# Fetching the table rows of the chosen tiles: one-hot products, or indirect DMAs from device memory

### What does this kernel compute?

```python
cluster_idx = jnp.argmax(cluster_gates, axis=-1)              # 8 clusters
...
sel_gates = jnp.take_along_axis(gates_by_cluster, cluster_idx[:, None, None], axis=1)[:, 0, :]
local_idx = jnp.argmax(sel_gates, axis=-1)
tile_idx = cluster_idx * TPC + local_idx                      # 0 to 63, per token
h = jax.nn.gelu(xf @ compress_w1 + compress_b1, approximate=False)
comp = jnp.tanh(h @ compress_w2 + compress_b2)
w1 = spline_w1[tile_idx]                                      # 2 x 16
b1 = spline_b1[tile_idx]                                      # 16
hh = jax.nn.relu(jnp.einsum('ni,nig->ng', comp, w1) + b1)
w2 = spline_w2[tile_idx]                                      # 16 x 1
b2 = spline_b2[tile_idx]                                      # 1
mag = jnp.einsum('ng,ngo->no', hh, w2) + b2
ffn_out = mag * directions[tile_idx] * output_scale[0]        # 128
y = xf + ffn_out                                              # then layer norm, silu
...
x = x + s * g                                                 # s: attention, g: silu of the above
```

### What was edited?

The table isn't loaded into SBUF but put together in device memory, in a tensor of 64 rows of 193 numbers, by five DMAs from device memory to device memory. VectorE forms the tile's number instead of the one-hot row. GpSimd waits for both and issues sixteen indirect DMAs, one for each token tile, each of which fetches 128 rows of 193 numbers into `picked`. The one-hot transposes, the table products and the copies of both are gone, and VectorE waits for the sixteen DMAs ahead of the spline.

```diff
+    rows_tab = nc.dram_tensor("rows_tab", (NTILES, TABW), F32, kind="Internal").ap()
...
-                             (table[:, TW1:TB1], L0_ffn_spline_w1.rearrange("t i g -> t (i g)")),
...
-                             (table[:, TDIR:TABW], L0_ffn_directions)):
...
+            for dst, src in ((rows_tab[:, TW1:TB1], L0_ffn_spline_w1.rearrange("t i g -> t (i g)")),
+                             (rows_tab[:, TB1:TW2], L0_ffn_spline_b1),
+                             (rows_tab[:, TW2:TB2], L0_ffn_spline_w2.rearrange("t g o -> t (g o)")),
+                             (rows_tab[:, TB2:TDIR], L0_ffn_spline_b2),
+                             (rows_tab[:, TDIR:TABW], L0_ffn_directions)):
+                sp.dma_start(dst, src, allow_slow_non_contiguous=True).then_inc(table_in, 16)
...
+            pool.wait_ge(table_in, 16 * 5)
+            pool.wait_ge(tile_ready, 1)
+            for t in range(NT):
+                pool.indirect_dma_start(picked[:, t, :], None, rows_tab, bass.IndirectOffsetOnAxis(ap=tile_idx[:, t:t + 1], axis=0))\
+                    .then_inc(picked_in, 16)
             for b in range(NB):
                 ts = slice(TB * b, TB * b + TB)
                 inv_sqrt(rstd[:, ts], mv[:, ts, 1], TB)
...
-            for i in range(8):
-                filled(act, f"pick{i}")
-                act.activation(picked[:, 2 * i:2 * i + 2, :], psum(f"pick{i}")[:, 0:2 * TABW].rearrange("p (a b) -> p a b", a=2),
-                               ACT.Copy).then_inc(bank_emptied[turn[f"pick{i}"][0]], 1)
...
-            def pick_rows():
-                pe.wait_ge(onehot_ready, 1)
-                for q in range(NQ):
-                    transposes(f"oneT{q}", [onehot[:, QT * q + i, :] for i in range(QT)])
...
-                        ins = pe.matmul(ob[:, TABW * k:TABW * k + TABW], oneT[:, P * t:P * t + P], table[:, :], start=True, stop=True)
-                    done(ins, name)
...
             scores(0, 1, two_components)
-            pick_rows()
             values(0, 1)
...
-            link(first_max(ohl[:, :, :], gate8[:, :, :]))
-            dve.tensor_tensor(onehot[:, :, :].rearrange("p t (c l) -> p t c l", c=NCL),
-                              bc(ohc[:, :, :].unsqueeze(3), [P, NT, NCL, TPC]),
-                              bc(ohl[:, :, :].unsqueeze(2), [P, NT, NCL, TPC]), ALU.mult).then_inc(onehot_ready, 1)
+            first_max(gate8[:, :, :], 0)
+            link(dve.tensor_scalar(row16[:, 2, :], row16[:, 2, :], -float(TPC), float(NTILES + TPC), ALU.mult, ALU.add))
+            dve.tensor_tensor(tile_idx[:, :], row16[:, 2, :], row16[:, 0, :], ALU.subtract).then_inc(tile_ready, 1)
...
-            for q in quarters:
-                filled(dve, f"oneT{q}")
-                dve.tensor_copy(oneT[:, QW * q:QW * q + QW], psum(f"oneT{q}")[0:NTILES, :]).then_inc(bank_emptied[q % 2], 1)
...
-            for i in (6, 7):
-                moved(dve, f"pick{i}")
+            dve.wait_ge(picked_in, 16 * NT)
             dve.wait_ge(comp_ready, 1)
```

More of the change, by code:

```diff
@@ L121, in kernel_program @@
         comp = sb("comp", [P, NT, 2])
-        table = sb("table", [NTILES, TABW])
         gamma = sb("gamma", [P, D])
@@ L128, in kernel_program @@
         oneT_room = sb("oneT_room", [P, N])
-        oneT = oneT_room[0:NTILES, :]
         cal_b = oneT_room[:, 0:NT * 8 * 7].rearrange("p (t a b) -> p t a b", t=NT, a=8)
-        onehot = sb("onehot", [P, NT, NTILES])
         sel8 = sb("sel8", [P, NT, 8])
@@ L134, in kernel_program @@
         ohc = sb("ohc", [P, NT, 8])
-        ohl = sb("ohl", [P, NT, 8])
+        tile_idx = sb("tile_idx", [P, NT], U32)
         cal_a = sb("cal_a", [P, NT, 8, 8])
@@ L228, in kernel_program @@
         cal_exp = sem("cal_exp")
-        onehot_ready = sem("onehot_ready")
+        table_in = sem("table_in")
+        tile_ready = sem("tile_ready")
+        picked_in = sem("picked_in")
         yhat_ready = sem("yhat_ready")
@@ L263, in kernel_program @@
         turns = {
-            0: ["xnT0", "xnT2", "oneT0", "oneT2"] + [f"S1.{h}.{j}" for h in range(2) for j in (2, 6)] + ["xn2T0", "xn2T2", "QT0", "vrep0.1", "vrep0.3", "b1T", "QT1", "vrep1.1", "vrep1.3",
+            0: ["xnT0", "xnT2"] + [f"S1.{h}.{j}" for h in range(2) for j in (2, 6)] + ["xn2T0", "xn2T2", "QT0", "vrep0.1", "vrep0.3", "b1T", "QT1", "vrep1.1", "vrep1.3",
                 "QT2", "vrep2.1", "vrep2.3", "QT3", "eo0", "eo1", "vrep3.1", "vrep3.3", "eo2", "eo3"],
-            1: ["xnT1", "xnT3", "pT0", "pT2", "wT", "oneT1", "oneT3"] + [f"S1.{h}.{j}" for h in range(2) for j in (3, 7)] + ["xn2T1", "xn2T3", "KT0", "KT1", "vtok3", "KT2",
+            1: ["xnT1", "xnT3", "pT0", "pT2", "wT"] + [f"S1.{h}.{j}" for h in range(2) for j in (3, 7)] + ["xn2T1", "xn2T3", "KT0", "KT1", "vtok3", "KT2",
                 "xgT0", "h0", "h2", "KT3", "h4", "h6", "s2_1"],
-            6: ["sc0", "sc2", "h0_0", "h0_2", "comp"] + [f"pick{i}" for i in range(0, NT // 2, 2)]
+            6: ["sc0", "sc2", "h0_0", "h0_2", "comp"]
                + ["ktok1.1", "vrep0.0", "vrep0.2", "cum", "vrep1.0", "vrep1.2", "idxT0", "idx", "vrep2.0", "vrep2.2", "xgT1", "h1", "h3", "gn0",
                   "vrep3.0", "vrep3.2", "h5", "h7", "s2_0"],
-            7: ["sigT", "sc1", "sc3", "h0_1", "h0_3"] + [f"pick{i}" for i in range(1, NT // 2, 2)]
+            7: ["sigT", "sc1", "sc3", "h0_1", "h0_3"]
                + ["vtok0", "ktok1.0", "tot", "y0", "vtok2", "idxT1", "y1", "y2", "y3"],
@@ L323, in _ @@
                              (gamma[:, :], L0_ffn_norm_gamma.partition_broadcast(P)),
-                             (beta[:, :], L0_ffn_norm_beta.partition_broadcast(P)),
-                             (table[:, TW1:TB1], L0_ffn_spline_w1.rearrange("t i g -> t (i g)")),
-                             (table[:, TB1:TW2], L0_ffn_spline_b1),
-                             (table[:, TW2:TB2], L0_ffn_spline_w2.rearrange("t g o -> t (g o)")),
-                             (table[:, TB2:TDIR], L0_ffn_spline_b2),
-                             (table[:, TDIR:TABW], L0_ffn_directions)):
-                sp.dma_start(dst, src).then_inc(ffn_in, 16)
+                             (beta[:, :], L0_ffn_norm_beta.partition_broadcast(P))):
+                sp.dma_start(dst, src).then_inc(ffn_in, 16)
+            for dst, src in ((rows_tab[:, TW1:TB1], L0_ffn_spline_w1.rearrange("t i g -> t (i g)")),
[4 more added lines that the diff above has]
+                sp.dma_start(dst, src, allow_slow_non_contiguous=True).then_inc(table_in, 16)
             for j, w in enumerate((L1_attn_W_q, L1_attn_W_k, L1_attn_W_v, L1_attn_W_o)):
@@ L736, in _ @@
             values(0, 0)
-            pe.wait_ge(ffn_in, 16 * 10)
+            pe.wait_ge(ffn_in, 16 * 5)
             def two_components(j):
@@ L1088, in calibrate, with first_max, first_mask @@
                 link(dve.tensor_tensor(gate8[:, :, :].rearrange("p a b -> p (a b)"), rows(1), rows(3), ALU.add))
-            def first_max(out8, values):
-                link(dve.tensor_reduce(row16[:, 0, :], values, AX.X, ALU.max))
-                link(dve.tensor_tensor(r3(4), values, bc(row16[:, 0, :].unsqueeze(2), [P, NT, 8]), ALU.is_equal))
+            def first_max(values, row):
+                link(dve.tensor_reduce(row16[:, row, :], values, AX.X, ALU.max))
+                link(dve.tensor_tensor(r3(4), values, bc(row16[:, row, :].unsqueeze(2), [P, NT, 8]), ALU.is_equal))
                 link(dve.tensor_tensor(r3(4), r3(4), bc(K("rev").unsqueeze(1), [P, NT, 8]), ALU.mult))
-                link(dve.tensor_reduce(row16[:, 0, :], r3(4), AX.X, ALU.max))
-                return dve.tensor_tensor(out8, r3(4), bc(row16[:, 0, :].unsqueeze(2), [P, NT, 8]), ALU.is_equal)
+                link(dve.tensor_reduce(row16[:, row, :], r3(4), AX.X, ALU.max))
+            def first_mask(out8, row):
+                return dve.tensor_tensor(out8, r3(4), bc(row16[:, row, :].unsqueeze(2), [P, NT, 8]), ALU.is_equal)
             calibrate(0)
-            link(first_max(ohc[:, :, :], gate8[:, :, :]))
+            first_max(gate8[:, :, :], 2)
+            link(first_mask(ohc[:, :, :], 2))
             link(dve.tensor_tensor(cal_a[:, :, :, :], sc[:, :, 0:NTILES].rearrange("p t (c l) -> p t c l", c=NCL),
@@ L1211, in _ @@
             dve.wait_ge(lg_ready, 1)
-            first_max(ohc[:, :, :], r3(0)).then_inc(exp_mask_ready, 1)
+            first_max(r3(0), 0)
+            first_mask(ohc[:, :, :], 0).then_inc(exp_mask_ready, 1)
             def chunk_product(b, c):
```

### Where does the old version spend its time?

How to read it: one execution, slowest core, us unless ns; L and a number is a source line. 1 busy time by engine, 2 the same in 40 slices (tenths; PEclk the granted TensorE clock), 3 DMA queues, 4 the chain that set the end, 5 groups by cost and what they waited for, 6 DMA issues and landing times.

```text
span 231.5 us, 6124 instructions
## 1 busy us (share of the span) xinstructions
PE 189.4 (82%) x2594; PEld 154.7 (67%) x2594; DVE 160.9 (69%) x454; ACT 93.3 (40%) x162; POOL 66.1 (29%) x74
## 2 busy tenths in 40 slices
PE   0288989999999999439699879898979769999742
PEld 0187324965798479439578758784869649999741
DVE  3785799897879647995878795992720767737175
ACT  2252987345342992135338044123603295313100
POOL 2348481900000595442530000001740002504210
PEclk9999999999999999958979997999999999999975
DMA  5849800000000019011110000000110000000246
GB/s 128 296 111 282 261 0 0 4 0 3 0 0 4 0 29 333 3 45 45 48 45 6 3 0 0 6 3 0 34 31 3 3 0 8 24 6 16 67 132 181
DMA packets 16314, 12.51 MB, mean 54 GB/s; under 512 B 2480, under 2 KB 13776, under 8 KB 16160
## 3 DMA queue, kind: packets, MB, share of 16 engines
q1 hardware_dynamic: 15216, 11.42, 16.4%
q0 software_dynamic: 512, 0.66, 1.1%
q10 hardware_dynamic: 560, 0.05, 0.2%
HBM read 8.65 MB, written 3.47 MB: 52 GB/s over the span
## 4 chain that ended last, share of the span: by engine, by line
PE 56%; DVE 22%; ACT 6%; POOL 6%; issue 6%; DMA 2%; SPq 0%; DVEq 0%; POOLq 0%; ACTq 0%
PE bank L814 7%; PE bank L706 6%; PE bank L853 5%; PE bank L830 5%; PE bank L924 3%; PE bank L651 3%; PE bank L801 3%; PE bank L640 3%; PE bank L686 3%; DMA x<-in_L_attn_x 2%; PE bank L916 2%; POOL rstd L383 2%; PE bank L808 2%; PE bank L720 2%; PE bank L851 2%
## 5 line engine op out<-in xcount | busy, mean ns | idle before, releaser
L706 PE MATMUL bank<-xn,ebuf 128*128 128x129 f32 x256 | 31.6, 287 | 6.7 <-ACT s L509 6.7
L706 PEld LDWEIGHTS bank<-xn,ebuf 128*128 128x128 f32 x256 | 31.1, 202 | 7.3 <-ACT s L509 6.9
L502 ACT ACTIVATE ebuf<-bank,nlse 128x512 f32<-128x512 f32 x32 | 21.2, 687 | 6.9 <-PE bank L693 5.0
L814 PE MATMUL bank<-sc,cst 128*128 128x128 f32 x128 | 19.1, 302 | 2.0 <-DVE cal_a L1234 2.0
L434 POOL DMA_INDIRECT ebuf<-rows_xn,idx_load x8 | 7.5, 940 | 45.5 <-DVE idx_store L1310 43.4
L814 PEld LDWEIGHTS bank<-sc,cst 128*128 128x128 f32 x128 | 16.9, 207 | 3.4 <-DVE cal_a L1234 2.2
L441 POOL DMA_INDIRECT rows_g<-ebuf,idx_store x8 | 7.5, 935 | 35.1 <-ACT ebuf L593 33.3
L382 POOL TENSOR_SCALAR veps<-mv 128x4 f32<-128x4 f32 (+1 forms) x10 | 2.9, 292 | 49.7 <-DVE mv L1017 44.1
L560 ACT ACTIVATE oneT_room<-bank 128x512 f32<-128x512 f32 x4 | 2.4, 599 | 30.1 <-PE bank L853 30.1
L640 PE MATMUL bank<-cst,xn 128*128 128x128 f32 x36 | 7.4, 349 | 8.1 <-DVE xn L1023 5.0
L575 ACT ACTIVATE pT<-bank,cst 128x512 f32<-128x512 f32 x16 | 9.7, 687 | 6.1 <-PE bank L808 6.1
(11 more groups left out here) (231 smaller groups left out, 474.9 us busy)
## 6 DMA issues: line engine op xcount, KB each, us to landing
w<-in_L_ffn_w SPq DMA_DIRECT2D x1, 2048.0 KB, 8.5
cst<-in_consts SPq DMA_DIRECT2D x1, 1092.5 KB, 8.4
x<-in_L_attn_x SPq DMA_DIRECT2D x4, 256.0 KB, 5.8
rows_g<-zeros SPq DMA_DIRECT2D x1, 1024.0 KB, 12.4
rows_xn<-xn SPq DMA_DIRECT2D x4, 256.0 KB, 2.3
picked_room<-rows_g SPq DMA_DIRECT2D x4, 256.0 KB, 3.6
out<-x SPq DMA_DIRECT2D x3, 256.0 KB, 2.3
b2r<-in_L_ffn_b SPq DMA_DIRECT2D x1, 320.0 KB, 3.3
```

The lines of the kernel that those rows point to most:

```text
L502: act.activation(ebuf[:, half % 2, j, :], psum(f"S{b}.{h}.{j}")[:, :], ACT.Exp, bias=nlse[:, TB * b + j:TB * b + j + 1], scale=1.0 / PSCAL ...
L706: ins = pe.matmul(ob[:, 0:D + 1], ebuf[:, half % 2, j, P * i:P * i + P], xn[:, TB * b + j, :], start=(j == 0), stop=(j == TB - 1))
L814: ins = pe.matmul(ob[:, P * c:P * c + P], K("repeat")[:, P * c:P * c + P], vtok[:, QT * (q % 2) + i, :], start=True, stop=True)
```

### What were the times without the change?

| | |
|---|---|
| median of 3 runs | 233.65 us (232.42 to 239.91) |
| profiled execution, its own time | 233.77 us |
| its span in the trace | 231.5 us |
| busy: TensorE, VectorE, ScalarE, GpSimd | 189.4, 160.9, 93.3, 66.1 us |
| chain that ended last | PE 56%, DVE 22%, ACT 6%, POOL 6%, issue 6%, DMA 2% |
| value products, L706 | 31.6 us busy, 6.7 us idle before them, for ScalarE's copies of s (L509) |
| table products, L720, of 55 to 110 us | 6.1 us busy |
| granted TensorE clock, mean | 0.951 of full |

### What did the forecast say?

The prediction took a chain on VectorE, GpSimd and ScalarE, waiting for the picked rows in SBUF, to bound the kernel: 233.65 + 12.2 (later spline) + 1 (last value products) = about 247 us, range 242 to 255 us.

### Faster or slower?

New time over old: 1.0461, so slower.

| | before | after |
|---|---|---|
| median | 233.55 us (4 runs, 232.42 to 239.91) | 243.83 us (4 runs, 242.54 to 245.48) |
| ratio, 95% interval | | 1.0461 (1.0367 to 1.0555) |
| span of the profiled execution | 231.5 us | 242.6 us |
| busy: TensorE, VectorE, ScalarE, GpSimd | 189.4, 160.9, 93.3, 66.1 us | 183.0, 157.4, 89.0, 81.6 us |
| granted TensorE clock, mean | 0.951 | 0.923 |

What follows compares the result with a forecast made beforehand.

Steps and rivals of the forecast that it cites:

- a chain on VectorE, GpSimd and ScalarE, not TensorE: From the picked products through the spline (67.30 us) to the copy of s (101.66 us), this chain sets the end.
- The time of the table products, taken from TensorE, would turn into idle time: Values(0,1) start some 8 us earlier, but TensorE then idles ahead of later copies, as ScalarE's in-order queue waits for y.
- The tile numbers at 55.5 us, GpSimd free: Last maximum ends about 55.1 us, plus two small operations; GpSimd is idle for 28.66 us before 75.05 us.
- the sum: Forecast times added up: tile number at 55.5 us, sixteen fetches 21.6 us, landing 2.4 us, spline at about 79.5 us.
- 1.35 us a fetch: Estimated step of each 128-row indirect DMA on GpSimd; sixteen take 21.6 us (19.4 to 28), to 77.1 us.
- Landing 2.4 us behind the sixteen, spline at 79.5 us: Landing time taken from the indirect stores; the spline starts 12.2 us later than its 67.30 us.
- Nothing behind it has slack: Between the spline and the second layer nothing can give the 12.2 us delay back.
- 1 us more for the last value products: First layer's last value products may cost 1 us more, after longer TensorE idle time and at a lowered clock.

### Why the prediction of 247 us, slower, was right

The main cause of the 10.3 us (233.55 to 243.83 us) is that VectorE's spline waits for sixteen indirect DMAs that GpSimd issues one behind the other, 1.29 us a step. The wait for the rows moved the spline from 67.30 to 79.00 us, 11.7 us later, and everything that hangs on it moved with it. VectorE's wait right ahead of the spline grew from 1.5 to 16.2 us, 14.7 us more, while about 3.0 us of its work on the one-hot rows went. Leaving out all sixteen fetches, with the rest of the change in place, took the spline to 62.30 us and the kernel to 227.07 us, 0.9726 (0.9611 to 0.9842) of the time before; leaving out eight took the spline to 67.68 us and the kernel to 234.04 us, the time of before the change (ratio 1.0043, 0.9982 to 1.0103).

Point by point:

- **What bounds this part: a chain on VectorE, GpSimd and ScalarE, not TensorE.** Right. From the spline to the copy of s that lets TensorE go on took 34.36 us before and 34.41 us after, though TensorE was busy 27.83 us in it before and 11.38 us after.
- **The time of the table products, taken from TensorE, would turn into idle time.** Right for the changed kernel. The second half's value products started at 58.11 instead of 66.61 us, and TensorE's wait ahead of the value products grew from 6.7 to 24.5 us. Products of 7.46 us put back in the same place left the kernel at 1.0523 (1.0409 to 1.0636) of the time before, against 1.0461 with none. Before the change the selection did lie on the path, by about 4.6 us of the spline's start, which the kernel without any fetch shows; but 3.0 us of these were VectorE's copies of the transposed one-hot rows and only 1.5 us the wait for the rows. The fetches spent all of it and 11.7 us more.
- **The tile numbers at 55.5 us, GpSimd free.** The tile numbers were ready at 55.58 us, but the first fetch began only at 56.46 us, 1.0 us later than the sum had it. The 0.9 us between the two stood in no term.
- **1.35 us a fetch, taken between 1.21 us (rows cost nothing) and 1.76 us (busy part grows with the rows).** A little high: 1.29 us a step, and from the start of the first fetch to the end of the last 20.3 us where sixteen times 1.35 us are 21.6 us. A fetch of 128 rows was mostly busy 0.95 us, where one of 80 rows in the second layer was busy 0.91 us, with the same 0.30 us to the next; so more rows cost almost nothing between these two, though no run changed the rows of one fetch alone. The Trainium skill, "DMA: Bandwidth & Descriptors", section "Anatomy of one DMA — SWDGE (gpsimd) path", says that many descriptors can be emitted before their added cost shows, and that most of a transfer's fixed cost of about 2.0 us is the confirmation of its last write. The trace agrees with the first; no run here splits the 2.2 us between the end of the last instruction and the start of the spline.
- **Landing 2.4 us behind the sixteen, spline at 79.5 us.** 2.2 us from the end of the last fetch, and 79.00 us: the shift was 11.7 us where 12.2 us were forecast. That the sum comes so close is in part luck. Its 2.4 us are a time from issue to landing, which from the start of the last fetch was 3.13 us; the sum came no lower because it added them behind a sixteenth step of 1.35 us. The late start (1.0 us) and the high pitch (1.3 us over the row) nearly cancelled too.
- **Nothing behind it has slack.** Right: the last stretch, from VectorE's last normalisation of the first layer to the end, is 117.79 us long in both traces, within the 117.19 to 120.05 us that it took in all six kernels.
- **1 us more for the last value products, at a lowered clock behind a longer idle time.** This step failed. They took 5.31 us where they had taken 5.95 us, at a granted clock of 0.71 of full speed (113.6 to 119 us) where it had been 0.64 (102 to 108 us). The wait right ahead of them grew shorter, from 6.75 to 5.30 us; the long one, 17.94 us, lies ahead of the tiles before them. With the long idle time filled by 14.54 us of products the last tiles still took 5.35 us, at 0.71, and the kernel 1.0477 (1.0308 to 1.0647) of the time before. With 7.46 us of products put back earlier they took 6.33 us, so half a microsecond either way in one trace says little; what these runs show is no cost from the long idle time. What sets the clock at these tiles stays open.

The last two value tiles in TensorE's timeline, before the change and after it:

```profile
101.88 5.94 PE L706 MATMUL bank<-xn,ebuf 128*128 128x129 f32 x32 [6.75 <-ACT s L509]
```

```profile
113.62 5.30 PE L708 MATMUL bank<-xn,ebuf 128*128 128x129 f32 x32 [5.30 <-ACT s L515]
```

The 3.2 us between 247 and 243.83 us are 0.5 us at the spline, 1.65 us at the last value tiles (1 us forecast, 0.65 us gained over their stretch) and, for the rest, rounding and the difference between the growth of the spans (11.1 us) and of the medians (10.3 us), which is within the spread of the runs.

### What carries over to other kernels?

A gather by indirect DMAs costs by the instruction, hardly by the row: price it as the wait before the first one starts, plus the pitch for each further one, plus the time from the start of the last one to its landing (here 0.9, 15 times 1.29 and 3.1 us). Take pitch and landing from other indirect DMAs in the trace, and compare the sum with the moment at which the engine that needs the rows is otherwise ready. Work taken from the engine with the largest busy share brings only what it held up at the next meeting point: here TensorE came to the second half's value products 8.5 us earlier, while a selection that cost nothing would have moved the spline by 4.6 us, and two thirds of that through VectorE's copies. Where such fetches can't be fewer, what needs only the first of them should wait for those alone, which this kernel doesn't do and which wasn't tried here.

### What did the runs show of the hardware that was not expected?

- **A fetch took 0.1 us longer beside VectorE's entropy sums.** Apart from the first of a row (1.22 us), GpSimd's fetches took 0.95 us while VectorE stood still and 1.06 us where the sums ran all the while or most of it: with eight fetches the one at 61.07 us took 1.07 us and the one at 62.44 us, just after the sums, 0.95 us. One in the kernel after, at 57.98 us, on which the sums began 0.35 us later, still took 0.95 us. The Trainium skill, "SBUF — State Buffer", section "A bandwidth-pool intuition that's wrong (but worth ruling out)", says that GpSimd can't write the descriptors of such a DMA, beside a `tensor_copy` of VectorE, until VectorE releases a port they share. Beside these sums, which are another operation, the trace shows no such block, only the 0.1 us; whether the port causes it isn't shown, as no run here took the sums away while fetches ran.
- **VectorE operations stretch beside GpSimd's.** Four products with two tensors read took 5.45 us while GpSimd scaled and shifted y, from 102.31 to 107.08 us, and four of the same 1.14 us with GpSimd idle, from 119.94 us. Before the change the same stall stood there, shared between two lines (2.21 and 3.32 us), so it adds nothing to the loss. GpSimd can be the one that loses: the same multiplication by gamma took it 4.16 us at 91.08 us, begun just after VectorE had started eight such operations, and 2.34 us at 102.31 us. The timeline of the kernel after:

```profile
102.31 5.45 DVE L1162 SCALAR_TENSOR_TENSOR s<-s,ratio,y 128x128 f32<-128x128 f32 x4
...
119.94 1.14 DVE L1162 SCALAR_TENSOR_TENSOR s<-s,ratio,y 128x128 f32<-128x128 f32 x4
```

```profile
91.08 4.16 POOL L422 TENSOR_TENSOR y<-y,gamma 128x1024 f32<-128x1024 f32 x1 [2.32 <-DVE y L1133]
...
102.31 2.34 POOL L422 TENSOR_TENSOR y<-y,gamma 128x1024 f32<-128x1024 f32 x1 [2.69 <-DVE y L1133]
104.73 2.35 POOL L423 TENSOR_TENSOR y<-y,beta 128x1024 f32<-128x1024 f32 x1
```

- **The granted clock didn't follow the length of the idle time.** Behind 17.9 us of idle TensorE the next 9.5 us had a clock of 0.79 (a mix of the levels of 1.2 and 2.4 GHz), and behind 3.3 us of idle time, with the rest filled by products at 1.00, it was 0.82 over 9.7 us; the last two value tiles had 0.71 in both.
